# Main attention in two fp32r parts, with head pairs in the two halves of the rows

## What was changed

Each operand is now split into two fp32r parts, and three products are stacked: 48 rows and one for the maximum, in fp32r as well. Two heads lie in the two halves of the 128 rows (rows 0 to 48 and rows 64 to 112). A step has the same 8 test and 8 score matmuls, but each uses one half of the rows; they are issued in turns, each test in the other half than the score ahead of it. The weighing is cut into four pieces of 256 queries, which stand after the second chunk of head 1, both chunks of head 2 and the first chunk of head 3. ScalarE instead of VectorE copies the context, and the rows of maxima are one cast rather than a cast, a subtraction and a cast. The split takes two operations rather than five. The stack loads carry the same number of bytes in as many transfers, with rows of 4 KB rather than 2 KB.

```diff
 GROUP = 4
 GROUPS = HEADS // GROUP
-SPLIT = 3
-
-PRODUCTS = ((0, 0), (0, 1), (1, 0), (0, 2), (2, 0), (1, 1))
+SPLIT = 2
+
+PRODUCTS = ((0, 0), (0, 1), (1, 0))
 STACK = HD * len(PRODUCTS)
-MAX_PARTS = 2
+SIDES = 2
+PAIRS = HEADS // SIDES
+
+
+def side_at(side, first, n):
+
+    return slice(side * P // SIDES + first, side * P // SIDES + first + n)
+
+
+def maximum_of(x):
+
+    k, chunk = divmod(x, QC)
+    side = 1 - k % SIDES
+    pair, t = divmod(k // SIDES, ST)
+    return pair * SIDES + side, t, chunk
 
 
 class Main(Turns):
...
 
     UNITS = {(1, 0): ("z", 0), (1, 1): ("q", 0), (1, 2): ("k", 0), (2, 0): ("v", 0), (2, 1): ("v", 1), (3, 0): ("z", 1), (3, 1): ("q", 1), (3, 2): ("k", 1)}
     MAXIMA = GROUP * QC
-    HALF_STEP = "scores", "test", "scores", "test", "weigh", "test", "test"
+    WEIGH_AFTER = (1, 1), (2, 0), (2, 1), (3, 0)
+    PIECE = SEQ // len(WEIGH_AFTER)
 
     def __init__(self):
         self.first_units = len(self.UNITS)
...
         pick = m.sb("pick", [P, P])
         proj = [m.sb(f"proj{n}", [P, SEQ]) for n in range(2)]
         mod = m.sb("mod", [P, SEQ])
-        rest = m.sb("rest", [P, SEQ])
-        parts = [m.sb(f"parts{n}", [P, SPLIT, SEQ], BF16) for n in range(2)]
-        q_stack = m.sb("q_stack", [P, HEADS, SEQ], BF16)
-        k_stack = m.sb("k_stack", [P, HEADS, SEQ], BF16)
+        parts = [m.sb(f"parts{n}", [P, SPLIT, SEQ], F32R) for n in range(2)]
+        q_stack = m.sb("q_stack", [P, PAIRS, SEQ], F32R)
+        k_stack = m.sb("k_stack", [P, PAIRS, SEQ], F32R)
+        ones = m.sb("ones", [1, SEQ])
         v_raw = m.sb("v_raw", [P, ST, DIM])
         v = m.sb("v", [P, ST, HEADS, 32])
         neg_max_half = m.sb("neg_max_half", [P, GROUP * ST, QC])
         neg_max = m.sb("neg_max", [P, GROUP * ST])
-        max_rest = m.sb("max_rest", [GROUP * ST, P])
-        neg_maxT = m.sb("neg_maxT", [GROUP * ST, MAX_PARTS, P], BF16)
+        neg_maxT = m.sb("neg_maxT", [GROUP * ST, P], F32R)
         probs = [[m.sb(f"probs{n}_{j}", [P, SEQ]) for j in range(GROUP)] for n in range(2)]
         context = m.sb("context", [P, SEQ])
         den = m.sb("den", [P, GROUP * SEQ // P])
...
         result_ready = m.sem("result_ready")
         result_out = m.sem("result_out")
         N_WEIGHTS = 12
-        STACK_DMAS = 2 * len(PRODUCTS)
+        STACK_DMAS = 2 * SIDES * len(PRODUCTS)
         chunk_at = lambda c: slice(c * 512, (c + 1) * 512)
 
         def split(engine, b, half, keys_at):
...
                     engine.wait_ge(unit_used, keys_at)
                 wait(engine, parts_out[n], (b * DC + half) * 16)
                 engine.nop(nofuse=True)
-                left = proj[n]
-                engine.tensor_copy(parts[n][:, 0, :], left[:, :])
-                for s in range(1, SPLIT):
-                    engine.drain()
-                    engine.tensor_tensor(rest[:, :], left[:, :], parts[n][:, s - 1, :], ALU.subtract)
-                    left = rest
-                    engine.drain()
-                    last = engine.tensor_copy(parts[n][:, s, :], left[:, :])
-                last.then_inc(parts_ready[n], 1)
+                engine.tensor_copy(parts[n][:, 0, :], proj[n][:, :])
+                engine.drain()
+                engine.tensor_tensor(parts[n][:, 1, :], proj[n][:, :], parts[n][:, 0, :].bitcast(F32), ALU.subtract).then_inc(parts_ready[n], 1)
                 engine.drain()
 
         with nc.Block() as block:
...
                 def store_parts(b, c):
                     for n, name in enumerate("qk"):
                         sp.wait_ge(parts_ready[n], b * DC + c + 1)
-                        sp.dma_start(d[f"{name}_parts"][:, c, :, :].rearrange("s p t -> p s t"), parts[n][:, :, :]).then_inc(parts_out[n], 16)
+                        sp.dma_start(d[f"{name}_parts"][:, c, :, :].rearrange("s p t -> p s t"), parts[n][:, :, :].bitcast(F32)).then_inc(parts_out[n], 16)
 
                 def load_stacks(b, c):
 
                     for n, (name, tile) in enumerate((("q", q_stack), ("k", k_stack))):
                         sp.wait_ge(parts_out[n], (b * DC + c + 1) * 16)
                         for r, product in enumerate(PRODUCTS):
-                            sp.dma_start(tile[r * HD:(r + 1) * HD, 8 * c:8 * c + 8, :], d[f"{name}_parts"][product[n], c, :, :].rearrange("(h j) t -> j h t", j=HD)).then_inc(stack_in[c], 16)
+                            for side in range(SIDES):
+                                sp.dma_start(tile[side_at(side, r * HD, HD), PAIRS // DC * c:PAIRS // DC * (c + 1), :].bitcast(F32),
+                                             d[f"{name}_parts"][product[n], c, :, :].rearrange("(h s j) t -> s j h t", s=SIDES, j=HD)[side]).then_inc(stack_in[c], 16)
 
                 def maxima_rows(g, turn):
 
                     sp.wait_ge(rows_ready, turn + 1)
-                    sp.dma_start(d["max_rows"][g, :, :, :].rearrange("s r q -> r s q"), neg_maxT[:, :, :]).then_inc(max_out, 16)
+                    sp.dma_start(d["max_rows"][g, :, :], neg_maxT[:, :].bitcast(F32)).then_inc(max_out, 16)
                     sp.wait_ge(max_out, turn * 16 + 16)
-                    sp.dma_start(q_stack[STACK:STACK + MAX_PARTS, g * GROUP:(g + 1) * GROUP, :].rearrange("s h t -> s (h t)"), d["max_rows"][g, :, :, :].rearrange("s r q -> s (r q)")).then_inc(max_in, 16)
+                    for side in range(SIDES):
+                        sp.dma_start(q_stack[side_at(side, STACK, 1), g * GROUP // SIDES:(g + 1) * GROUP // SIDES, :].bitcast(F32),
+                                     d["max_rows"][g, :, :].rearrange("(h s t) q -> s h (t q)", s=SIDES, t=ST)[side:side + 1]).then_inc(max_in, 16)
 
                 def spread_denominators(turn):
 
...
                 for dst, src in ((bias_v, "l1_bias_v"), (am_b, "l1_am_b"), (am_w, "l1_am_w"), (cons, "l1_cons"), (pick, "c_pick")):
                     sp.dma_start(dst[:, :], d[src]).then_inc(weights_in, 16)
                 sp.wait_ge(one_row, 1)
-                rows = slice(STACK, STACK + MAX_PARTS)
-                sp.dma_start(k_stack[rows, 1:, :], k_stack[rows, 0:1, :].to_broadcast([MAX_PARTS, HEADS - 1, SEQ])).then_inc(ones_in, 16)
+                for side in range(SIDES):
+                    sp.dma_start(k_stack[side_at(side, STACK, 1), :, :].bitcast(F32), ones[:, None, :].to_broadcast([1, PAIRS, SEQ])).then_inc(ones_in, 16)
                 store_parts(0, 0)
                 load_stacks(0, 0)
                 maxima_rows(0, 0)
...
                         if x == 0 and g % 2 == 0:
                             half, of = g % GROUPS // 2, b + g // GROUPS
                             pe.wait_ge(stack_in[half], of * 16 * STACK_DMAS + 16 * STACK_DMAS)
-                        (j, t), chunk = divmod(x // QC, ST), x % QC
-                        h = g % GROUPS * GROUP + j
-                        pe.matmul(take_test()[:, :], q_stack[0:STACK, h, t * P:(t + 1) * P], k_stack[0:STACK, h, chunk_at(chunk)], start=True, stop=True).then_inc(test_done, 1)
+                        j, t, chunk = maximum_of(x)
+                        pair, side = divmod(g % GROUPS * GROUP + j, SIDES)
+                        rows = side_at(side, 0, STACK)
+                        pe.matmul(take_test()[:, :], q_stack[rows, pair, t * P:(t + 1) * P], k_stack[rows, pair, chunk_at(chunk)], start=True, stop=True).then_inc(test_done, 1)
                     elif kind == "rows":
                         tile = take_test()
                         pe.wait_ge(neg_max_ready, b * GROUPS + g + 1)
...
                             pe.wait_ge(rden_in, (b * GROUPS + g + 1) * 16)
                         pe.matmul(take_test()[:, :], pick[:, :], rden[:, chunk_at(x)], start=True, stop=True).then_inc(test_done, 1)
 
-                def scores(g, t, j):
-                    h = g * GROUP + j
+                def scores(b, g, t, j, queue, weight):
+
+                    pair, side = divmod(g * GROUP + j, SIDES)
+                    rows = side_at(side, 0, STACK + 1)
                     tile = take_unit()
                     for chunk in range(QC):
-                        last = pe.matmul(tile[:, chunk_at(chunk)], k_stack[0:STACK + MAX_PARTS, h, t * P:(t + 1) * P], q_stack[0:STACK + MAX_PARTS, h, chunk_at(chunk)], start=True, stop=True)
-                    last.then_inc(unit_done, 1)
-
-                def weigh(b, s, chunk, last_turn):
+                        step = pe.matmul(tile[:, chunk_at(chunk)], k_stack[rows, pair, t * P:(t + 1) * P], q_stack[rows, pair, chunk_at(chunk)], start=True, stop=True)
+                        if chunk == QC - 1:
+                            step.then_inc(unit_done, 1)
+                        if queue:
+                            do_test(b, *queue.pop(0))
+                        if weight and (j, chunk) in plan.WEIGH_AFTER:
+                            weigh(*weight[:2], plan.WEIGH_AFTER.index((j, chunk)), weight[2])
+
+                def weigh(b, s, piece, last_turn):
 
                     g, t = divmod(s, ST)
-                    if chunk == 0:
```

(70 more changed lines are left out.)

## The computation

```python
q = (hidden_states @ Wq + bq).reshape(b, s, NH, HD).transpose(0, 2, 1, 3)   # b=4, s=1024, NH=16, HD=16
k = (hidden_states @ Wk + bk).reshape(b, s, NH, HD).transpose(0, 2, 1, 3)
v = (hidden_states @ Wv + bv).reshape(b, s, NH, HD).transpose(0, 2, 1, 3)
scores = jnp.einsum('bhqd,bhkd->bhqk', q, k) / jnp.sqrt(jnp.asarray(HD, q.dtype))
mod = jax.nn.sigmoid(hidden_states @ cg_W + cg_b + (cons_vec @ am_W + am_b))
scores = scores * mod.transpose(0, 2, 1)[..., None]
probs = jax.nn.softmax(scores, axis=-1)
ctx = jnp.einsum('bhqk,bhkd->bhqd', probs, v).transpose(0, 2, 1, 3).reshape(b, s, h)
```

## The kernel as it stood

| | us |
|---|---|
| median of three runs | 3670.18 |
| the profiled execution's own time | 3678.91 |
| its span in the trace | 3677.2 |
| main attention, stretch 1700 to 2566: busy TensorE / VectorE / ScalarE | 756.0 / 576.9 / 463.6 of 866 |
| granted TensorE clock in that stretch | 0.97 |
| ScalarE: mean of one exponential of 128x1024 (four a step) | 1.022 |
| VectorE: copies of the context out of the accumulator | 19.4 in all, 16 of 1.214 |
| stretch 1500 to 1606 (80 maxima before the first step): busy TensorE / VectorE | 93.9 / 88.3 of 106 |

### One profiled run, no edit

One profiled execution on the slowest core, in us unless ns is written; L12 is line 12 of the kernel. 1 busy time (PEld: TensorE's weight loads), 2 busy tenths in 40 slices (PEclk: granted clock), 3 DMA queues, 4 the chain that ended last, 5 costly groups with the idle time before them and its releaser, 6 DMA issues. The chain is left out here.

```text
span 3677.2 us, 45117 instructions
## 1 busy us (share of the span) xinstructions
PE 3026.3 (82%) x14970; PEld 1727.0 (47%) x14971; DVE 2416.0 (66%) x3826; ACT 1327.0 (36%) x1575; POOL 871.3 (24%) x530
## 2 busy tenths in 40 slices
PE   7814888845998997699889899897899999999986
PEld 4502677745998996122223223221444444444443
DVE  4567677535666665667667677683677777776773
ACT  2200121121444442055545455455244444443331
POOL 1200566503445442110110110100211121121210
PEclk9955899956999998599999999999899999999998
DMA  3100333351222222423313303300100111011011
GB/s 119 69 30 6 75 88 88 49 195 41 64 58 61 71 34 54 74 29 59 59 14 59 69 5 60 56 8 23 39 30 10 44 44 44 10 56 55 6 44 58
DMA packets 121862, 189.35 MB, mean 51 GB/s; under 512 B 35453, under 2 KB 85650, under 8 KB 115280
## 3 DMA queue, kind: packets, MB, share of 16 engines
q1 hardware_dynamic: 94960, 152.80, 16.1%
q0 software_dynamic: 26752, 34.64, 5.8%
HBM read 124.65 MB, written 61.08 MB: 51 GB/s over the span
## 5 line engine op out<-in xcount | busy, mean ns | idle before, releaser
L2015 DVE TENSOR_REDUCE main_neg_max_half<-main_test 128x1 f32<-128x512 f32 x1024 | 652.2, 685 | 236.1 <-PE main_test L1838 222.4
L1945 ACT ACTIVATE main_probs<-main_score 128x1024 f32<-128x1024 f32 x512 | 501.2, 1022 | 436.1 <-PE main_score L1853 435.6
L1838 PE MATMUL main_test<-main_k_stack,main_q_stack 96*128 96x512 bf16 x1024 | 386.4, 409 | 114.1 <-DVE main_neg_max_half L2015 72.0
L2544 ACT ACTIVATE packed_probs<-packed_score 128x1024 f32<-128x1024 f32 x256 | 262.4, 1025 | 400.2 <-PE packed_score L2424 397.1
L2663 DVE TENSOR_REDUCE packed_neg_max_half<-packed_test 128x1 f32<-128x512 f32 x512 | 333.2, 685 | 96.9 <-PE packed_test L2405 92.8
L1838 PEld LDWEIGHTS main_test<-main_k_stack,main_q_stack 96*128 96x128 bf16 x1024 | 85.9, 98 | 520.6 <-DVE main_neg_max_half L2015 464.6
L1853 PE MATMUL main_score<-main_q_stack,main_k_stack 98*128 98x512 bf16 x1024 | 312.6, 389 | 19.8 <-ACT main_mod L1929 6.0
L1865 PE MATMUL main_acc<-main_probs,main_v 128*32 128x512 f32 x2048 | 278.6, 614 | 6.4 <-DVE main_context L2007 4.3
L2436 PE MATMUL packed_acc<-packed_probs,packed_v 128*64 128x512 f32 x1024 | 266.1, 628 | 0.0
L2405 PE MATMUL packed_test<-packed_k_a,packed_q_a 128*128 128x512 f32 x512 | 209.9, 452 | 56.6 <-DVE packed_neg_max_half L2663 45.9
L2608 POOL TENSOR_TENSOR packed_q_a<-packed_raw_q,packed_q_a 64x1024 fp32r<-64x1024 f32 x32 | 76.4, 2388 | 666.6 <-DVE packed_k_a L2660 619.8
(11 more groups left out here) (398 smaller groups left out, 6504.9 us busy)
## 6 DMA issues: line engine op xcount, KB each, us to landing
keep_ffn_w_raw<-in_l_w SPq DMA_DIRECT2D x16, 1024.0 KB, 5.9
keep_ffn_w_raw<-in_l_w SPq DMA_DIRECT2D x24, 512.0 KB, 4.5
main_q_stack<-scratch_q_parts SPq DMA_DIRECT2D x48, 256.0 KB, 9.8
main_k_stack<-scratch_k_parts SPq DMA_DIRECT2D x48, 256.0 KB, 19.3
packed_rden<-scratch_rden SPq DMA_DIRECT2D x32, 256.0 KB, 3.5
scratch_q_parts<-main_parts SPq DMA_DIRECT2D x8, 768.0 KB, 4.0
scratch_k_parts<-main_parts SPq DMA_DIRECT2D x8, 768.0 KB, 6.1
scratch_xn<-linattn_xn SPq DMA_DIRECT2D x4, 1024.0 KB, 6.6
```

Of the source, the lines that this page charges most:

```text
L1838: pe.matmul(take_test()[:, :], q_stack[0:STACK, h, t * P:(t + 1) * P], k_stack[0:STACK, h, chunk_at(chunk)], start=True, stop=True).then_i ...
L1945: act.activation(probs[t % 2][j][:, :], take_unit()[:, :], ACT.Exp).then_inc(unit_used, 1)
L2015: dve.tensor_reduce(neg_max_half[:, x // QC, x % QC:x % QC + 1], take_test()[:, :], AX.X, ALU.max, negate=True).then_inc(test_used, 1)
L2544: act.activation(probs[h % 2][t % RING][:, :], take_unit()[:, :], ACT.Exp).then_inc(unit_used, 1)
```

## Timing with the edit

The edit cost 10.8% of the run time.

The changed kernel takes 4077.32 us (median of four, 4044.35 to 4083.8) against 3670.05 us before: a ratio of 1.108, with an interval of 1.102 to 1.114. The profiled execution has a span of 4042.4 us, 365 us more than before. All of that is in the main attention, and nearly all in its 128 steps.

A forecast was written before the change was run, and what follows sets the result against it. TensorE's order of work was taken to bound the step at 6.29 us; four intervals without a piece (2.5) plus four with one (3.3), less 0.2, give 5.6 us, saving 90 us over 128 steps: 3580 us, range 3525 to 3665.

The forecast's parts named there:

- The two halves run at once: Main attention, TensorE: a score and a test in different row halves run together, a pair costing about 0.25 us, not 0.47.
- A piece of weighing: Main attention, TensorE: 256 queries take some 0.57 us, so an interval with a piece takes 0.25 + 0.57 = 0.82 us.
- The step was to become shorter by its order: Main attention: a step falls from 6.29 to 5.6 us, saving 0.7 us x 128 = 90 us.
- the 0.2 us that the second test tile was to smooth out: Main attention step: the second test tile takes some 0.2 us off 5.8 us, leaving 5.6 us.
- the 0.02 us a matmul that the forecast counted: TensorE: an fp32r matmul of 512 columns follows another after 0.24 us, against 0.22 us in bf16.
- strongest way to the other side: Main attention: halves don't run together, step 6.7 us, kernel about 3715 us; chance of slower 0.12.
- The context copies on ScalarE: Main attention: ScalarE gets 16 copies, each of which may hold up a step by a microsecond.

## Review

### Why the prediction was wrong

The prediction was 3580 us, faster by some 90 us; the kernel takes 4077 us, slower by 407. The main cause is TensorE's clock, which stays at half speed for most of the steps. Point by point:

- **The clock was left out. This is the step that failed, and the main cause of the slowdown.** The forecast priced every matmul at its distance to the next one at the full clock and doesn't mention the clock; the kernel before had a granted clock of 0.97 in the steps of this stage. In the changed kernel it is 0.65: 956 of 1366 us run at the half clock, against some 60 before, and a step takes 10.12 us there instead of 6.59. By this estimate the clock makes about 310 of the 365 us by which the profiled execution is longer. With TensorE's order of before, fp32r matmuls over 48 and 49 rows take 3981 us at a clock of 0.73, and the same instructions over 112 and 113 rows take 3750 us at 0.96. So stacking 48 rows in half of the array, rather than 96 rows over most of it, keeps the clock down. In the kernel before, the steps brought the clock back by themselves some microseconds after each pause. In the changed one they don't: but for one at the very end, each rise came with dense matmuls over all 128 rows and 128 columns, such as a projection, and the clock fell again in the midst of the steps, once right behind a wait of only 1.26 us. The Trainium skill, "TensorE: Matmul & The Clock Gate", Part 1, says that "the default state is throttled, and activity releases the throttle". The traces agree for the kernel before; but with tests and scores over 48 rows the clock stayed at half while TensorE was busy for 79.64 of 80 us, and there the measurement decides.
- **Rows aren't all of it; the order counts too.** The 407 us can be taken apart by runs. The old order with fp32r over 112 and 113 rows costs 80 us over the kernel before, at a clock of 0.96. With the operands in two halves of 48 and 49 rows it costs 193 us more, at 0.74. The turns and the four pieces cost another 134 us, at 0.65. (Taken in another sequence, the shares could differ.) In the original bf16 form the turns and pieces lowered the clock only from 0.97 to 0.94. With scores over 113 rows and tests over 48 in turn, each weight load stood exposed (a matmul cost 0.72 us at the half clock instead of 0.43), and the clock was 0.60, though half of the matmuls drove 113 rows. That exposed weight loads are what makes the order count is likely, but was not tested by itself.
- **The two halves run at once: right, but it was worth less than forecast.** A score and a test in different halves start within 0.01 us of each other. The pair was priced at 0.25 us and took 0.43, since behind a piece of weighing (256 queries) the weight load of fp32r (0.18 us) has nothing to hide under. A piece of weighing took 0.57 us, as estimated. So an interval from one piece to the next is 1.00 us rather than 0.82. The Trainium skill, the same page, Part 3, says that a weight load overlaps running matmuls only when it goes to another row group. A load behind the weighing, which uses all rows, agrees with that; but with all tests and scores on the same 48 rows a matmul started every 0.43 us at the half clock, and its load of 0.28 us stayed hidden, and there the measurement decides. With test and score put into the same half in the changed kernel's order it took 4312 us, so that the overlap does save some 230 us here.
- **The step was to become shorter by its order; it became longer, even at the full clock.** The forecast was a fall from 6.29 to 5.6 us, because the tests would come more evenly. At the full clock it took 6.59 us. The excess is four times 0.18 us for the pairs, the 0.2 us that the second test tile was to smooth out and didn't, and 0.07 us in the four other intervals. The four intervals with a piece come in a row, and TensorE sets their pace (1.00 us against the 0.63 us of a reduction); in the others it waits for VectorE (0.34 us before one test), so that none of the time that VectorE waited was won. fp32r itself costs more than the 0.02 us a matmul that the forecast counted: with the old order a step takes 6.82 us at the full clock in two halves, and 6.84 us over 112 rows, against 6.29 us in bf16. The turns and pieces brought it down to 6.59. In bf16, where no pair runs at once, they cost: 6.80 us a step, and 3780 us, 2.8% slower. At the full clock throughout, the changed kernel would have taken about 3670 + 128 x 0.30 = 3708 us (an estimate), still slower than before and outside the forecast range.
- **The prediction's strongest way to the other side was the wrong one.** It was that the halves would not run together, for 3715 us. They do run together. The clock was not among the rivals, though the trace of the kernel before shows that it does fall in this stage: it is 0.67 in the stretch from 1500 to 1606 us, where TensorE only follows VectorE's maxima.
- **Minor terms.** The context copies on ScalarE take 16.3 us in all and hold TensorE's weighing up by about half a microsecond in total, less than the microsecond each that was allowed for.

What stays open: the order in turns was not run with fp32r over 112 rows, so that the share of the rows in the changed kernel's own order rests on the bf16 run (0.94) beside it, which differs in the number format too. The runs over 112 and over 48 rows also carry different values. No run says whether it is rows, products or something that goes with them that decides about the clock.

### What to carry to other kernels

Before matmuls are packed into half of the rows, ask what happens to the clock: fewer driven rows may save no time where another engine sets the pace, and here they cost up to half of TensorE's speed in everything around them. Read the granted clock of the stage first, and look whether the steps bring it back by themselves after a pause. Keep matmuls of one layout together: each change from the column strips of the weighing to tests and scores, and each between 113 rows and 48 of them, exposed a weight load here, of 0.18 us in fp32r against 0.10 us in bf16 at the full clock.

### What the runs showed of the hardware

- A TensorE that is busy nearly all the time can stay at the half clock: with tests and scores over 48 rows it was busy for 79.64 of 80 us at 0.50, while the same sequence over 112 rows regained the full clock 6 us after a pause.
- In the changed kernel the clock fell in the midst of the steps, behind a wait of 1.26 us, and, but for one rise at the very end, came back only with matmuls over all 128 rows and 128 columns.
- Two matmuls in different halves of the rows, writing different tiles of PSUM, start at the same moment (2124.78 both).
- A weight load of 128 fp32r columns takes 0.18 to 0.19 us at the full clock and 0.28 to 0.29 us at the half clock, whether of 48 or 112 rows, against 0.10 us at the full clock in bf16. The Trainium skill, "TensorE: Matmul & The Clock Gate", "LDWEIGHTS (loading the stationary operand)", gives columns / 1.2, thus 107 ns, whatever the rows. That is near the bf16 loads here, and the rows indeed make no difference; for fp32r the measured 0.18 us decides.
- Between a matmul over 113 rows and one over 48 of them, at the half clock, the start-to-start time is 0.72 us instead of the 0.43 us between matmuls over the same rows.
